# A two-layer graph block: the back part's input tiles turned as f32 and split behind the turn

### What is the reference?

```python
h = relu(layernorm(x))
seq = (h @ W_seq).reshape(N, H, DH)
scores = leaky_relu(score1[:, :, None] + score2[:, None, :], 0.2)   # seq . a1, seq . a2
scores = scores + (1.0 - adj)[None] * -65500.0
attn = softmax(scores, axis=-1)
hidden = einsum('hij,jhd->ihd', attn, seq).reshape(N, D)
x = x + elu(hidden @ W_out + b_out)
h = relu(layernorm(x))
q = round(min(h / act_alpha, 1) * 15)             # 4 bits
support = relu(q @ quantised(weight) * scales)
support_q = round(min(support / act_alpha2, 1) * 15)
x = x + (adj @ support_q) * out_scale
```

### What does the change do?

`seqh` loses its 33rd column. The constant columns of the staged values are made once on GpSimd (`wvals`) and copied into the values' buffer head by head, with a semaphore `weights_in` that TensorE waits for. In the back part the tile is turned as f32 straight from `seqh` (four f32 transposes), ScalarE copies the turned tile out of PSUM as the f16 high half, and VectorE subtracts it for the low half, as the first thing of its step. The copies by ScalarE ahead of the turn and GpSimd's subtraction are gone.

```diff
-        seqh = sb("seqh", [P, NT, H, C], F32)
+        seqh = sb("seqh", [P, NT, H, DH], F32)
...
+            def weight_columns():
+
+                pool.wait_ge(vals_ready, 1)
+                pool.wait_ge(prep_chain, 5)
+                for a in range(2):
+                    pool.tensor_scalar(wvals[:, :, :, 2 * a], expab[:, a], pc("den_c"), None, ALU.mult).then_inc(weights_made, 1)
+                pool.tensor_scalar(expab_den, expab[:], pc("den_c"), None, ALU.mult).then_inc(weights_made, 1)
+                pool.wait_ge(weights_made, 3)
+                for a in range(2):
+                    pool.tensor_tensor(wvals[:, :, :, 2 * a + 1], expab_den[:, a], wvals[:, :, :, 2 * a], ALU.subtract
+                                       ).then_inc(weights_made, 1)
+                pool.wait_ge(weights_made, 5)
+
+            weight_columns()
             for h in range(H):
+                if h >= 2:
+                    pool.wait_ge(mask_free, (h - 1) * UG)
+                pool.tensor_copy(weights[:, h % 2, :, :, DH], wvals[:, :, h, :]).then_inc(weights_in, 1)
...
-            def hidden_low(t):
-                pool.wait_ge(hid_high, t + 1)
-                if t >= 2:
-                    pool.wait_ge(hidp_ready, t - 1)
-                pool.tensor_tensor(heads_of(hid16[:, t % 2, 1]), seqh[:, t, :, 0:DH], heads_of(hid16[:, t % 2, 0]),
-                                   ALU.subtract).then_inc(hid_low, 1)
...
-            def hidden_high(t):
-
-                act.wait_ge(r_free, H if t < NT // 2 else H + 1)
-                if t >= 2:
-                    act.wait_ge(hidp_ready, t - 1)
-                    act.wait_ge(hid_low, t - 1)
-                act.activation(heads_of(hid16[:, t % 2, 0]), seqh[:, t, :, 0:DH], ACT.Copy).then_inc(hid_high, 1)
...
                     act.wait_ge(hidp_ready, u + 1)
                     if u >= 2:
                         act.wait_ge(zsum_ready, u - 1)
-                    act.activation(hidT[:, u % 2].rearrange("p l c n -> p (l c) n"), bank16[u % 2], ACT.Copy
-                                   ).then_inc(hidT_ready, 1)
-                if t >= 1 and t + 1 < NT:
-                    hidden_high(t + 1)
+                    act.activation(hidT[:, u % 2, 0].rearrange("p c n -> p (c n)"), bank[u % 2][:], ACT.Copy
+                                   ).then_inc(hid_high, 1)
...
             for t in range(C_STEPS):
+                u = t
+                if u < NT:
+                    dve.wait_ge(hid_high, u + 1)
+                    dve.tensor_tensor(hidT[:, u % 2, 1].rearrange("p c n -> p (c n)"), bank[u % 2][:],
+                                      hidT[:, u % 2, 0].rearrange("p c n -> p (c n)"), ALU.subtract).then_inc(hidT_ready, 1)
                 u = t - 3
                 if 0 <= u < NT:
...
                 u = t
                 if u < NT:
-                    pe.wait_ge(hid_low, u + 1)
+                    pe.wait_ge(r_free, H if u < FIRST_HALF else H + 1)
                     if u < 2:
                         pe.wait_ge(evac_done, H * NB + 1 + u)
                     else:
                         pe.wait_ge(hidT_ready, u - 1)
-                    for part in range(2):
-                        for c in range(KC):
-                            ins = pe.transpose(bank16[u % 2][:, part * KC + c, :], hid16[:, u % 2, part, c * P:(c + 1) * P],
-                                               identh[:])
+                    for c in range(KC):
+                        ins = pe.transpose(bank[u % 2][:, c * P:(c + 1) * P], seqh[:, u, HK * c:HK * (c + 1), :].rearrange("p h d -> p (h d)"), identf[:])
                     ins.then_inc(hidp_ready, 1)
```

More of the change, by code:

```diff
@@ L57, in gat_block_kernel @@
     KC = D // P
+    HK = P // DH
     C = DH + 1
@@ L103, in gat_block_kernel @@
         wq = sb("wq", [P, KC, D], F16)
-        vtmp = sb("vtmp", [P, 2, 2, NT, C], F32)
+        vtmp = sb("vtmp", [P, 2, 2, NT, DH], F32)
+        wvals = sb("wvals", [P, NT, H, 4], F16)
         sums = sb("sums", [P, 2, NT, 2, C], F32)
@@ L175, in gat_block_kernel @@
         tvals = comb[:].rearrange("p t c -> p (t c)")[:, 2 * DH:2 * DH + NT * H].rearrange("p (t h) -> p t h", t=NT)
+        expab_den = s12[:].rearrange("p t k -> p (t k)").rearrange("p (a t h) -> p a t h", a=2, t=NT)
         arow = comb[:].rearrange("p t c -> p (t c)")[:, 0:2 * DH].rearrange("p (a d) -> p a d", a=2)
@@ L184, in gat_block_kernel @@
         h2 = carve(2 * D).rearrange("p (b n) -> p b n", b=2)
-        hid16 = vflat[:, 0:4 * D].rearrange("p (b l n) -> p b l n", b=2, l=2)
         qb = vflat[:, 4 * D:6 * D].rearrange("p (b n) -> p b n", b=2)
@@ L230, in gat_block_kernel @@
             "s1T_copied s1_stored wo_part_ready wo_max_ready wo_high wo_ready zback_ready maxes_ready")
[L231 to L236, removed]
+        gmax_ready, negs_ready, prep_chain, prep_dve, prep_exp, vals_ready, scaled, high_ready = sems(
+            "gmax_ready negs_ready prep_chain prep_dve prep_exp vals_ready scaled high_ready")
+        staged, weights_made, weights_in, mask_free, act_masks, masks_made, masks_ready = sems(
+            "staged weights_made weights_in mask_free act_masks masks_made masks_ready")
+        bank_full, evac_done, comb_mul, comb_add, rden_done, r_free, gate, x1_loaded, hid_high = sems(
+            "bank_full evac_done comb_mul comb_add rden_done r_free gate x1_loaded hid_high")
         hidp_ready, hidT_ready, zsum_ready, z_ready, e_ready, r_ready, x1_ready, cbn_done, cstats_ready, cve = sems(
@@ L260, in gat_block_kernel @@
         values = vparts[:].rearrange("p b t (a l c) -> p b a l t c", a=2, l=2)
+        weights = vparts[:].rearrange("p b t (k c) -> p b t k c", k=4)
         block = ctx.enter_context(nc.Block())
@@ L375, in _ @@
                                    pattern=[[-1, P]], channel_multiplier=1).then_inc(const_ready, 1)
-            pool.memset(seqh[:, :, :, DH], 1.0).then_inc(ones_ready, 1)
             pool.wait_ge(const_ready, 6)
@@ L449, in _ @@
                     weight_scale()
-            def hidden_low(t):
-                pool.wait_ge(hid_high, t + 1)
-                if t >= 2:
-                    pool.wait_ge(hidp_ready, t - 1)
-                pool.tensor_tensor(heads_of(hid16[:, t % 2, 1]), seqh[:, t, :, 0:DH], heads_of(hid16[:, t % 2, 0]),
-                                   ALU.subtract).then_inc(hid_low, 1)
-            hidden_low(0)
-            hidden_low(1)
             for t in range(C_STEPS):
-                if 2 <= t < NT:
-                    hidden_low(t)
                 u = t - 3
@@ L512, in keep_seq @@
                 act.wait_ge(seqp_ready, u + 1)
-                act.activation(seqh[:, u, :, 0:DH], heads_of(bank[2 + u % 2][:]), ACT.Copy, scale=pc("ws_back")).then_inc(seq_done, 1)
+                act.activation(seqh[:, u, :, :], heads_of(bank[2 + u % 2][:]), ACT.Copy, scale=pc("ws_back")).then_inc(seq_done, 1)
             def keep_adjacency(t):
@@ L607, in _ @@
                     weight_squares()
-            def hidden_high(t):
-                act.wait_ge(r_free, H if t < NT // 2 else H + 1)
-                if t >= 2:
-                    act.wait_ge(hidp_ready, t - 1)
-                    act.wait_ge(hid_low, t - 1)
-                act.activation(heads_of(hid16[:, t % 2, 0]), seqh[:, t, :, 0:DH], ACT.Copy).then_inc(hid_high, 1)
-            hidden_high(0)
-            hidden_high(1)
             act.wait_ge(params_ready, 1)
@@ L767, in prepare @@
                 dve.tensor_scalar(pc("den_c"), pc("v_bound"), DEN_TOP / V_TOP, None, ALU.mult).then_inc(prep_chain, 1)
-                dve.wait_ge(ones_ready, 1)
-                dve.wait_ge(prep_chain, 5)
-                dve.tensor_scalar(seqh[:, :, :, DH], seqh[:, :, :, DH], pc("den_c"), None, ALU.mult).then_inc(vals_ready, 1)
             def scale_factors():
                 dve.wait_ge(prep_exp, 1)
+                dve.wait_ge(prep_chain, 5)
                 dve.tensor_scalar(expab[:], expab[:], pc("v_r"), V_TOP, ALU.mult, ALU.mult).then_inc(vals_ready, 1)
@@ L777, in scale_factors @@
                 dve.tensor_scalar(uvals[:, :, :, 1], uvals[:, :, :, 1], -1.0, None, ALU.mult).then_inc(vals_ready, 1)
-                dve.wait_ge(vals_ready, 3)
+                dve.wait_ge(vals_ready, 2)
             scale_weights()
@@ L875, in combine @@
                 dve.wait_ge(rden_done, n)
-                dve.tensor_tensor(seqh[:, tiles, h, 0:DH], comb[:, tiles, 0:DH],
+                dve.tensor_tensor(seqh[:, tiles, h, :], comb[:, tiles, 0:DH],
                                   rden[:, tiles].unsqueeze(2).to_broadcast([P, count, DH]), ALU.mult).then_inc(r_free, 1)
@@ L890, in stage_values @@
                     ins = dve.tensor_tensor(part[:, a], seqh[:, tiles, h, :],
-                                            expab[:, a, tiles, h].unsqueeze(2).to_broadcast([P, count, C]), ALU.mult)
+                                            expab[:, a, tiles, h].unsqueeze(2).to_broadcast([P, count, DH]), ALU.mult)
```

(6 more changed lines are left out.)

### Where does the old version spend its time?

One profiled execution on the slowest core, in us unless ns is written; L12 is line 12 of the kernel. 1 busy time (PEld: TensorE's weight loads), 2 busy tenths in 40 slices (PEclk: granted clock), 3 DMA queues, 4 the chain that ended last, 5 costly groups with the idle time before them and its releaser, 6 DMA issues.

```text
span 621.5 us, 21047 instructions
## 1 busy us (share of the span) xinstructions
PE 567.4 (91%) x9526; PEld 472.9 (76%) x9526; DVE 527.3 (85%) x650; ACT 485.9 (78%) x379; POOL 80.7 (13%) x159
## 2 busy tenths in 40 slices
PE   2899978997999999899999999999899789899997
PEld 2566538987998998899999999999899344444443
DVE  4779769899999999999999999999994689994321
ACT  2879899999999999999999998998500668875000
POOL 3533030000000000000003100000000455531000
PEclk9789998999999999999999999999899999999999
DMA  8967560210110212110110210110034000000312
GB/s 315 374 252 293 197 221 3 71 70 2 71 71 2 71 71 70 70 60 14 70 53 21 71 49 25 71 44 28 3 119 156 1 1 1 2 2 2 118 69 85
DMA packets 16377, 51.04 MB, mean 82 GB/s; under 512 B 5152, under 2 KB 5408, under 8 KB 13216
## 3 DMA queue, kind: packets, MB, share of 16 engines
q1 hardware_dynamic: 15904, 49.70, 21.7%
q10 hardware_dynamic: 384, 0.00, 0.0%
HBM read 45.36 MB, written 4.33 MB: 80 GB/s over the span
## 4 chain that ended last, share of the span: by engine, by line
ACT 42%; PE 24%; DVE 21%; issue 8%; DMA 3%; POOL 2%; DVEq 0%; ACTq 0%; POOLq 0%
ACT region L540 39%; PE bank L1122 9%; PE bank L1020 5%; DVE region L846 4%; PE bank L1105 4%; DVE region L838 4%; PE bank L1109 2%; DVE region L952 2%; DMA region<-in_adj 2%; DVE vparts L984 2%; DVE lnst L954 2%; DVE region L964 2%; DVE sums L856 1%; DMA region<-in_L_gnn_W_seq 1%; PE bank L1042 1%
## 5 line engine op out<-in xcount | busy, mean ns | idle before, releaser
L1105 PE MATMUL bank<-vparts,region 128*128 128x132 f16 x4096 | 368.2, 222 | 23.8 <-DVE sums L856 18.2
L1105 PEld LDWEIGHTS bank<-vparts,region 128*128 128x128 fp8e4 x4096 | 364.5, 97 | 27.3 <-issue 26.6
L1109 PE MATMUL bank<-vparts,adjT 128*128 128x66 f16 x4096 | 367.6, 193 | 0.2 <-issue 0.2
L1109 PEld LDWEIGHTS bank<-vparts,adjT 128*128 128x128 fp8e4 x4096 | 363.8, 98 | 0.0
L540 ACT ACTIVATE region<-s1row,sharps 128x2048 fp8e4<-128x2048 f32 x182 | 345.5, 1996 | 4.9 <-DMA s1row<-s_rows 4.9
L846 DVE TENSOR_TENSOR region<-region,adjT 128x2048 uint32<-128x2048 uint32 x64 | 146.4, 2288 | 5.0 <-ACT region L540 3.9
L838 DVE TENSOR_SCALAR region<-s1row,negs 128x2048 uint8<-128x2048 f32 x74 | 93.9, 1280 | 0.0
L1122 PE MATMUL bank<-region,adjT 128*128 128x512 f16 x256 | 56.1, 379 | 0.0
L856 DVE TENSOR_REDUCE sums<-bank 128x198 f32<-128x396 f32 x96 | 47.0, 517 | 8.5 <-PE bank L1109 8.5
L1122 PEld LDWEIGHTS bank<-region,adjT 128*128 128x128 fp8e4 x256 | 25.0, 98 | 30.2
L1173 PE MATMUL bank<-wout,region 128*128 128x512 f16 x192 | 44.1, 379 | 0.0
(11 more groups left out here) (139 smaller groups left out, 507.3 us busy)
## 6 DMA issues: line engine op xcount, KB each, us to landing
region<-in_adj SPq DMA_DIRECT2D x8, 2048.0 KB, 9.9
s1row<-s_rows SPq DMA_DIRECT2D x16, 1024.0 KB, 4.6
s1row<-in_x SPq DMA_DIRECT2D x4, 1024.0 KB, 7.3
region<-in_x SPq DMA_DIRECT2D x4, 1024.0 KB, 9.5
out_x<-s1row SPq DMA_DIRECT2D x16, 256.0 KB, 2.0
region<-in_L_gnn_W_seq SPq DMA_DIRECT2D x1, 1024.0 KB, 5.8
vparts<-in_L_gnn_W_out SPq DMA_DIRECT2D x1, 1024.0 KB, 10.9
vparts<-in_L_gnn_weight SPq DMA_DIRECT2D x1, 1024.0 KB, 5.4
```

Source lines behind the costliest of these rows:

```text
L1105: pe.matmul(acc_bank(head, b)[:, q * HC:(q + 1) * HC], masks[:, head % SLOTS, key, tile], vparts[:, head % 2, key, :], start=key == 0 and ...
L1109: ins = pe.matmul(acc_bank(head, b)[:, q * HC + 2 * C:(q + 1) * HC], adjT8[:, key, tile], vparts[:, head % 2, key, 2 * C:HC], start=False, ...
```

### What were the times without the change?

| what | us |
|---|---|
| median of 3 runs (lowest, highest) | 623.7 (623.16, 627.95) |
| profiled execution, its time | 623.25 |
| its span in the trace | 621.5 |
| PE busy, of the span | 567.4 (91%) |
| DVE busy | 527.3 (85%) |
| ACT busy | 485.9 (78%) |
| POOL busy | 80.7 (13%) |

### Faster or slower?

Change in run time: +1.7%.

The changed kernel takes 636.11 us (median of 6 runs, 633.94 to 636.96) against 624.1 us of the kernel before (also 6 runs), 12.0 us more; the ratio is 1.0172, 95% interval 1.014 to 1.0204. In the two profiled executions the spans are 635.2 and 621.5 us, 13.7 us apart; the profiled execution of the changed kernel is the longest of its six (636.96 us), that of the kernel before one of its shorter ones (623.25 us).

The account below looks back on a forecast made before the run. It took a ring through VectorE, TensorE and ScalarE to bound the back part: 6.1 us a step against 4.76, 14 us over eleven steps, plus about 2 at the start and 0 to -2 from staged values: 638 us, range 629 to 645.

Parts of the forecast that it names:

- The ring: Back part, steps 5 to 15: VectorE's low half waits on a loop through TensorE and ScalarE; 6.1 us a step against 4.76.
- the f32 turns: TensorE, back part: four f32 turns behind the quantised tile's turn, about 0.5 us.
- The 0.8: TensorE, back part: from VectorE's end of the quantised tile to the end of its turn, 0.8 us.
- The low half: VectorE, back part: the new subtraction, first in its step, adds 0.68 us.
- the high half: ScalarE, back part: copy of the turned tile, 0.66 us, which VectorE's low half waits for.
- The steps in the ring: Back part, steps 5 to 15: eleven steps losing 1.3 us each, 14 us.
- the start: Start of the back part: tile 0's low half waits for VectorE's second combination, z behind low halves; about 2 us more.
- the other side: Back part: quantised tile early enough, ring doesn't bind, steps 4.6 us, end about 620 us; faster by over 1% 0.06.
- The last instruction of VectorE's step: VectorE, back part: L984, 1.24 us beside GpSimd's subtraction, 0.42 at its shortest; the change takes the slowness away.
- the 4.6 of the forecast: Back part: VectorE's step in us by work alone, no loss, if no ring binds.
- The value columns: Heads: savings in the staged values lie under ScalarE or TensorE for most heads; 0 to -2 us.

### Why was the prediction right, and which steps missed?

The forecast was 638 us, in a range of 629 to 645, and slower; measured were 636.11 us for 624.1. The main cause: the subtraction that makes the f16 low half was put first in VectorE's step of the back part, and VectorE stood idle 0.90 us ahead of it in the steady steps, waiting for a high half that in turn waited for VectorE's own earlier work. The step took 5.52 us for 4.76.

- **The main cause was named.** The step's end was forecast to wait in a ring: VectorE's low half, its work to the quantised tile, TensorE's two turns (of the quantised tile, then of the f32 input tile), ScalarE's high half, and the next low half. The trace shows this ring link by link. The test: the same kernel with nothing but VectorE's low half moved from the first to the last place of its step takes 619.75 us for 636.11, at 4.53 us a step. All the work is the same; 16.4 us hang on where one 0.69 us instruction stands in a program. The Trainium skill says in "PSUM — Partial Sum Buffer", section "Engine vs sequencer instructions", that the queues of ScalarE, VectorE and GpSimd are strict first-in-first-out. The traces agree: with the f32 turn moved ahead of the quantised tile's, the turned tile was ready at 529.47 us, but ScalarE's high half started only at 531.35, behind h2 (ScalarE's normalised tile of an older step), which had waited until 530.63 for GpSimd.
- **The ring was sized too long.** Forecast were 6.1 us, measured 5.52. The term that missed is TensorE's: 0.8 us from the end of the quantised tile on VectorE to the end of its turn, and 0.5 for the f32 turns behind it; they took 0.90 together (538.39 to 539.29). The 0.8 was read from a step of the kernel before in which TensorE was still busy with matmuls when the quantised tile was done at 523.74, and began its turn 0.41 us later, at 524.15:

```profile
521.56 2.75 PE L1173 MATMUL bank<-wout,region 128*128 128x512 f16 x12
```

In the changed kernel TensorE stood waiting (1.23 us), and began 0.06 us after the quantised tile. The f32 turns took 0.61 us and not 0.5, but started at 538.68, while the quantised ones, by their modelled ends, still ran. The low half counts with 0.60 us (start to start of the next instruction), not 0.68, and the high half with 0.60, not 0.66. So the steps lost 0.76 to 0.79 us each and not 1.3.
- **A second ring was missed.** ScalarE's program has h2 of tile t-4 ahead of the high half of t, and h2 waits for GpSimd's scalars of statistics that VectorE makes behind the low half. With TensorE's ring opened alone (the f32 turn ahead of the quantised tile's, one run) the step stays at 5.45 us and the time at 634.15; with ScalarE's opened alone (high half ahead of the exponential and h2, one run) it stays at 5.53 us and 633.56. With both opened the step is 4.54 us and the time 624.06, that of the kernel before (ratio 0.9993, 0.997 to 1.0016). The second ring changed nothing in the sum, as it is 0.07 us shorter than the first, but opening only the named ring wins almost nothing: 634.15 us is within the changed kernel's own spread, 633.94 to 636.96.
- **The steps in the ring and the start: two errors that met.** Forecast were 14 us for eleven steps and 2 us for the start; the traces have 7.9 us in the ten steps between tiles 2 and 12, and 5.2 us in the start, from the end of the last head's first combination to tile 2. That the total came close is in part luck: with the ring at its measured length and the rest of the sum as it stood, 633 to 634 us would have come out. In the start, the bias step of tile 0 has to stand behind the low half of tile 2; it began 9.7 us after that combination, for 6.6 before. A part of this is the clock: the granted clock was 0.74 between 486 and 490 us (1.00 before), and twelve matmuls took 4.31 us for 2.75. This 1.6 us is not bound to the change: TensorE stood idle 2.42 us ahead of these matmuls in all five kernels that turn the tile as f32, and three of them kept a clock of 1.00 there (low half last, high half first on ScalarE, both rings opened), while one (f32 turn first) showed 0.58; the kernel with the value columns alone, whose back part is that of before, showed 0.50. The rest is order: at a clock of 1.00 the bias step came 8.1 us after the combination with both rings opened and the low half still first, and 6.4 us with the low half last. This is also why these two kernels, with steps of 4.54 and 4.53 us, take 624.06 and 619.75 us. How the 5.2 us split over many executions was not measured.
- **The gain that was granted to the other side is real.** The last instruction of VectorE's step (L984 before, L981 after) was forecast to fall from 1.24 to 0.42 us without GpSimd's subtraction beside it, and fell to 0.42. In the kernel before itself it takes 1.24 us in the eight steps in which that subtraction runs and 0.41 to 0.43 in the eight behind them. The Trainium skill, "SBUF — State Buffer", section "Who interferes with whom", says that VectorE in a mode that takes both port pairs and GpSimd lock one another out for a whole instruction. The trace agrees in its direction: GpSimd's subtraction starts first (523.83 against 523.99) and keeps its 1.11 us, and VectorE's instruction ends 0.29 us behind it. The gain shows once the rings are open: with the low half last the step of 4.53 us is 0.23 under that of before, near the 4.6 of the forecast, and the kernel that has it is 1% faster than the one before (0.9903, 0.9876 to 0.9931).
- **The value columns** were put at 0 to -2 us. By themselves they gave 624.56 us against 625.43 of the kernel before measured beside them; the ratio, 0.9978 (0.9959 to 0.9997), makes it about -1.4 us.

### What carries over to other kernels?

In a software pipeline over several engines, moving work to another engine also moves it to a place in that engine's program. Before counting its duration, follow each wait of the new instruction round until it comes back to the same engine in the step before; the sum of that ring is the step, if it is longer than the busiest engine's work. Take a link's time from how long the work itself takes and not from a moment at which the engine was still busy with something else. Put an instruction whose input comes late at the end of its engine's step, where a result of the same step is not needed at once. And go on to the next ring after the first is open: here two of them, through different engines, differed by 0.07 us; opening one alone left the step at 5.45 or 5.53 us, opening both gave 4.54 and won 12 us, and taking the instruction out of the first place won 16.

### What was not expected of the hardware?

Four f32 turns behind four f16 turns cost TensorE little: 0.90 us from VectorE's last write to the end of both, where the modelled ends of each by itself are 0.40 and 0.61 us after their starts. The granted clock after the same short gap of TensorE differed between executions: after 2.42 us idle it was 0.74 and 0.58 in the traces of two kernels and 1.00 in those of three others.
